# Second attention of a fused two-layer model: decays as products of sigmoids instead of exponentials of summed logarithms, an eighth level in place of a carried state, the convolution read from PSUM, another order

## What was changed

- A decay is now a product of sigmoids. ScalarE takes the tanh of half the logit, GpSimd turns it into the sigmoid, and builds all levels' decays by doubling: each level is kept in a tile of its own, and then the right halves are multiplied by the last column of the left halves. The sums on TensorE, the three bf16 parts, the logarithms and the exponentials are gone.
- The two states are gone. An eighth level, of 4 heads instead of 8 units, carries the first tile to the second, in the scores and in the mixing.
- A token's own product of q and k, and the whole of the first level, come from element products on GpSimd that a matmul with ones sums (3 matmuls of 512 columns); the 16 matmuls of bw with the masked pairs are gone from this part.
- The convolution's taps are read from PSUM; ScalarE makes the first tap from PSUM for every step, with no copy of the projection. VectorE makes the other three.
- Masks of all levels are applied by VectorE from PSUM. VectorE adds levels 1 to 7 to the scores, GpSimd the first one. VectorE scales the right halves of all 8 levels of the mixing, where GpSimd did five of seven.
- In the mixing the results of the three largest levels are copied by ScalarE, and levels 5 and 6 compute only the blocks that are used.
- The order of the work between the levels is new on every engine.

```diff
-    for level in range(NL):
-        half = 1 << level
-        mid = (t // (2 * half)) * 2 * half + half
-        mats.append(np.where(t >= mid, (s >= mid) & (s <= t), (s > t) & (s < mid)))
...
-    IN_BANK = (6, 4, 6, 0)
-    EPS = 1e-5
-    RING = 3
+    FIRST_BANKS = (6, 4, 2, 0)
+    LEVELS = NL + 1
+    MASKED = 5
+    LATE = (6, 7)
+    HALF = P // 2
...
+        decay = sb("decay", [P, U, P])
+        right_decay = sb("right_decay", [P, LEVELS, U, HALF])
+        left_weight = sb("left_weight", [P, NL, U, P])
...
-                def sum_gates(unit, bank, sums):
-                    for part in range(3):
-                        last = nc.tensor.matmul(bank_of(unit % U, bank), g_parts[:, part, unit, :], sums16[:, sums, :],
-                                                start=part == 0, stop=part == 2)
-                    return last
...
+                def own_products(m):
+                    pe.wait_ge(qk_ready, 2 * m + 1)
+                    if m:
+                        pe.wait_ge(right_ready, LEVELS * m)
+                        pe.wait_ge(aT_ready, 2 * m)
+                    else:
+                        pe.wait_ge(conv_step, convolved(3, 0))
+                    for half in range(2):
+                        last = nc.tensor.matmul(c.psum[:, half, :], c.ones, qk[:, units_of(half), :],
+                                                start=True, stop=True)
+                    last.then_inc(own_done, 1)
...
+                def turn_left(n, level, t=0):
+                    pe.wait_ge(left_done, 2 * level_at(n, level))
+                    if level > 1 or t:
+                        pe.wait_ge(left_ready, turn_at(n, level, t) - 1)
+                    for h in range(HG):
+                        v = left_tile[:, h, :] if level == NL else left_weight[:, level, t * HG + h, :]
+                        last = nc.tensor.transpose(slot(h, 2), v, c.ident)
+                    last.then_inc(left_turned, 1)
+                def join(n, level):
+                    pe.wait_ge(pairs_ready, level_at(n, level))
+                    pe.wait_ge(left_ready, turn_at(n, level, 1 if level < NL else 0))
+                    pe.wait_ge(y_scaled_done, LEVELS * n + level)
+                    if level < NL:
+                        for u in range(U):
+                            last = nc.tensor.matmul(slot(u, 3, HALF), left_tok[:, level % 2, u, :],
+                                                    pairs[:, level % 2, u, :], start=True, stop=True)
+                    else:
+                        for h in range(HG):
+                            last = nc.tensor.matmul(slot(h, 3), left_tok[:, level % 2, h, :],
+                                                    of_last(pairs[:, level % 2])[:, h, :], start=True, stop=True)
+                    last.then_inc(y_done, 1)
...
+                def mix_level(n, level):
+                    bank = 2 + level % 2
+                    pe.wait_ge(right_ready, LEVELS * n + level + 1)
+                    if level < 2:
+                        pe.wait_ge(mix_begun, 2 * n + level + 1)
+                    elif level < MASKED + 2:
+                        pe.wait_ge(mix_kept, MASKED * n + level - 1)
+                    else:
+                        pe.wait_ge(late_mix_kept, 3 * n + level - MASKED - 1)
...
+                    for u in range(0 if level == NL else U):
+                        if level < MASKED:
+                            last = nc.tensor.matmul(slot(u, bank, HALF), left_weight[:, level, u, :],
+                                                    right_decay[:, level, u, :], start=True, stop=True)
                         else:
+                            width = 1 << level
+                            for at in range(0, HALF, width):
+                                last = nc.tensor.matmul(
+                                    c.psum[2 * at:2 * at + width, bank, u * width:(u + 1) * width],
+                                    left_weight[:, level, u, 2 * at:2 * at + width],
+                                    right_decay[:, level, u, at:at + width], start=True, stop=True)
+                    last.then_inc(mix_done, 1)
...
+                def step(n):
+                    ahead, ahead2, before = n + 1 < STEPS, n + 2 < STEPS, n > 0
+                    pair(n)
+                    turn_left(n, 1, 0)
+                    if ahead:
+                        project(2, n + 1, 0)
+                    turn_left(n, 1, 1)
+                    if ahead:
+                        project(2, n + 1, 1)
+                    join(n, 1)
+                    turn_left(n, 2, 0)
+                    if before:
+                        turn_output(n - 1, 0)
+                    turn_left(n, 2, 1)
+                    if before:
+                        turn_output(n - 1, 1)
+                    join(n, 2)
+                    turn_left(n, 3, 0)
+                    if ahead:
+                        project(3, n + 1, 0)
+                    turn_left(n, 3, 1)
+                    if before:
+                        project_output(n - 1, 0)
+                    join(n, 3)
+                    turn_left(n, 4, 0)
+                    if before:
+                        project_output(n - 1, 1)
+                    turn_left(n, 4, 1)
+                    if ahead:
+                        project(3, n + 1, 1)
+                    join(n, 4)
+                    turn_left(n, 5, 0)
+                    turn_v(n)
+                    turn_left(n, 5, 1)
+                    if ahead:
+                        decay_logits(n + 1)
+                    join(n, 5)
+                    turn_left(n, 6, 0)
+                    gate_logits(n)
+                    turn_left(n, 6, 1)
+                    pair_tiles(n)
+                    join(n, 6)
+                    turn_left(n, 7)
+                    if ahead:
+                        turn_w(n + 1)
+                    turn_s(n, 0)
+                    join(n, 7)
+                    if ahead2:
+                        project(0, n + 2, 0)
+                    turn_s(n, 1)
+                    if ahead2:
+                        project(0, n + 2, 1)
+                    for t in range(2):
+                        turn_a(n, t)
+                    for t in range(2):
+                        own_mix(n, t)
+                    mix_level(n, 0)
+                    mix_level(n, 1)
+                    if ahead:
+                        turn_bw(n + 1)
+                    mix_level(n, 2)
+                    if ahead2:
+                        project(1, n + 2, 0)
+                    mix_level(n, 3)
+                    if ahead2:
+                        project(1, n + 2, 1)
+                    mix_level(n, 4)
+                    if ahead:
+                        own_products(n + 1)
+                    mix_level(n, 5)
+                    mix_level(n, 6)
+                    if ahead:
+                        next_products(n + 1)
+                    mix_level(n, 7)
+                    outputs(n)
...
+                def first_tap(p, m, part):
...
+                    for h in range(2 * part, 2 * part + 2):
+                        last = nc.scalar.activation(conv[:, p, h, :], head_of(h, first_bank(p, m)), ACT.Copy,
+                                                    scale=conv_all[:, min(w, V), m * HG + h, TAPS - 1:TAPS])
+                    last.then_inc(first_tap_done, 1)
...
+                def copy_decay_logits(m):
+                    act.wait_ge(e_lin_done, m + 1)
+                    if m:
+                        act.wait_ge(right_kept, LEVELS * m)
+                    nc.scalar.activation(of_tiles(decay[:, :, :]), by_tile(c.banks(6, 2, T)), ACT.Copy).then_inc(e_copied, 1)
+                def decay_tanh(m):
+                    act.wait_ge(e_copied, m + 1)
+                    nc.scalar.activation(decay[:, :, :], decay[:, :, :], ACT.Tanh, scale=0.5).then_inc(e_tanh, 1)
...
+                def convolve(p, m, part):
+                    w = ORDER[p]
+                    heads_of = range(2 * part, 2 * part + 2)
+                    done = convolved(p, m, part) - 6
+                    dve.wait_ge(first_tap_done, part_of(p, m, part))
+                    for back in range(1, TAPS):
+                        for i, h in enumerate(heads_of):
+                            if back > 1:
+                                dve.wait_ge(conv_step, done + 2 * (back - 2) + i + 1)
+                            to = conv[:, p, h, back:T]
+                            nc.vector.scalar_tensor_tensor(
+                                to, head_of(h, first_bank(p, m))[:, 0:T - back],
+                                conv_all[:, min(w, V), m * HG + h, TAPS - 1 - back:TAPS - back], to, ALU.mult, ALU.add
+                                ).then_inc(conv_step, 1)
+                def mask_pairs(n, level):
+                    dve.wait_ge(pairs_done, 2 * n + (2 if level == NL else 1))
+                    if level > 2:
```

(165 more changed lines are left out.)

1226 lines of the change are left out of this document (526 added, 700 removed).

## The program it belongs to

```python
q = short_conv(h @ Wq, cq)          # likewise k, v, w
g = jax.nn.log_sigmoid(h @ Wf1 @ Wf2)
beta = jax.nn.sigmoid(h @ Wb)
w = l2norm(w)
def step(carry, xs):                # one token after the other
    Sk, Sv = carry
    q_t, k_t, v_t, w_t, g_t, b_t = xs
    gt = jnp.exp(g_t)
    bw = b_t[:, :, None] * w_t
    Sk = Sk * gt[:, :, None, :] + k_t[..., :, None] * bw[:, :, None, :]
    Sv = Sv * gt[..., None] + bw[..., None] * v_t[:, :, None, :]
    s = jnp.einsum('bhd,bhdm->bhm', q_t, Sk) * SCALE
    a = jax.nn.softmax(s, axis=-1)
    o_t = jnp.einsum('bhm,bhmd->bhd', a, Sv)
    return ((Sk, Sv), o_t)
o = o * jax.lax.rsqrt(jnp.mean(o * o, axis=-1, keepdims=True) + EPS)
o = o * norm_w * jax.nn.sigmoid(gate)
return o.reshape(b, t, -1) @ Wo
```

## Where the time went without the edit

| what | value |
|---|---|
| timed runs | 980.44 and 979.98 us |
| the profiled execution's own time | 969.56 us |
| its span on the slowest core (core 3) | 967.8 us |
| spans of the 8 cores | 954.0 to 967.8 us |
| TensorE busy over the span | 798.0 us, 82% |
| VectorE busy | 533.9 us, 55% |
| ScalarE busy | 356.4 us, 37% |
| GpSimd busy | 320.2 us, 33% |
| granted TensorE clock, share of full, 8 cores | 0.825 to 0.855 |
| first and last of the 4 reciprocals of the softmax's sums, one per step | 572.9 and 859.7 us |

### One profiled run, no edit

One profiled execution on the slowest core, in us unless ns is written; L12 is line 12 of the kernel. 1 busy time (PEld: TensorE's weight loads), 2 busy tenths in 40 slices (PEclk: granted clock), 3 DMA queues, 4 the chain that ended last, 5 costly groups with the idle time before them and its releaser, 6 DMA issues. The chain is left out here.

```text
span 967.8 us, 12609 instructions; the slowest of 8 cores (954.0 to 967.8 us)
## 1 busy us (share of the span) xinstructions
PE 798.0 (82%) x4964; PEld 713.7 (74%) x4964; DVE 533.9 (55%) x883; ACT 356.4 (37%) x796; POOL 320.2 (33%) x180
## 2 busy tenths in 40 slices
PE   5689697998788597777959888999899998983697
PEld 4478695997687496666848788988888797982475
DVE  2886438456673613222598776976569554542221
ACT  1332262255136124221554363435433453412230
POOL 2364315543671430200216234623435323430000
PEclk9876577679678789689879899978887769987699
DMA  7501000200000000400480010301010001002200
GB/s 222 190 0 58 19 1 23 77 1 22 1 1 1 22 1 1 135 8 1 87 226 23 1 34 10 89 2 33 1 33 2 1 1 33 2 1 32 94 1 12
DMA packets 40086, 36.32 MB, mean 38 GB/s; under 512 B 15273, under 2 KB 30460, under 8 KB 40028
## 3 DMA queue, kind: packets, MB, share of 16 engines
q1 hardware_dynamic: 40028, 35.52, 13.4%
HBM read 35.25 MB, written 0.26 MB: 37 GB/s over the span
## 5 line engine op out<-in xcount | busy, mean ns | idle before, releaser
L2362 DVE SCALAR_TENSOR_TENSOR s_act_in<-s_pre,s_conv_all,s_act_in 128x256 f32<-128x256 f32 x144 | 98.1, 740 | 9.8 <-ACT s_act_in L2307 9.2
L1247 POOL TENSOR_TENSOR d_a_level<-d_a_all,square_mats 128x1024 f32<-128x1024 f32 x24 | 61.3, 2564 | 88.1 <-PE psum L756 51.8
L1068 DVE SCALAR_TENSOR_TENSOR d_qkv<-d_pre,d_conv_all,d_qkv 128x256 f32<-128x256 f32 x108 | 89.4, 889 | 1.4 <-POOL d_qkv L1205 0.9
L756 PE MATMUL psum<-d_X,d_a_level 128*128 128x64 f32 x384 | 70.2, 359 | 14.5 <-DVE d_X L1119 13.7
L756 PEld LDWEIGHTS psum<-d_X,d_a_level 128*128 128x128 f32 x384 | 67.4, 272 | 16.5 <-issue 15.3
L1896 PE MATMUL psum<-hT,h_w_in 128*128 128x256 f32 x256 | 63.7, 407 | 0.0
L1968 PE MATMUL psum<-s_pairs_level,s_uj 128*128 128x64 f32 x384 | 54.1, 303 | 8.8 <-DVE s_y_scaled L2385 8.8
L1968 PEld LDWEIGHTS psum<-s_pairs_level,s_uj 128*128 128x128 f32 x384 | 53.0, 221 | 9.5 <-issue 7.8
L1896 PEld LDWEIGHTS psum<-hT,h_w_in 128*128 128x128 f32 x256 | 52.1, 207 | 9.1 <-issue 1.6
L701 PE MATMUL psum<-hT,h_w_in 128*128 128x256 f32 x192 | 54.3, 442 | 5.0 <-ACT d_v_tok L943 3.3
L953 ACT ACTIVATE d_y<-psum 128x256 f32<-128x256 f32 x48 | 18.6, 388 | 99.3 <-PE psum L756 99.3
(11 more groups left out here) (355 smaller groups left out, 1802.8 us busy)
## 6 DMA issues: line engine op xcount, KB each, us to landing
ahead<-L_ffn_routed_w SPq DMA_DIRECT2D x2, 1408.0 KB, 14.9
h_w_in<-L_attn_wq SPq DMA_DIRECT2D x4, 512.0 KB, 4.4
h_w_in<-L_attn_wk SPq DMA_DIRECT2D x4, 512.0 KB, 5.5
h_w_in<-L_attn_wv SPq DMA_DIRECT2D x4, 512.0 KB, 6.3
h_w_o<-L_attn_wo SPq DMA_DIRECT2D x4, 512.0 KB, 4.6
h_w_in<-L_attn_Wk SPq DMA_DIRECT2D x4, 512.0 KB, 6.8
h_w_in<-L_attn_Ww SPq DMA_DIRECT2D x4, 512.0 KB, 5.8
h_w_in<-L_attn_Wq SPq DMA_DIRECT2D x4, 512.0 KB, 4.2
```

Source lines behind the costliest of these rows:

```text
L756: last = nc.tensor.matmul(half_bank(i, 4), a_level[:, level % RING, i, :], pair_halves(X[:, i:i + 1, :], level, 0)[:, 0], start=True, stop ...
L1068: op = nc.vector.scalar_tensor_tensor(to, source, weight, to, ALU.mult, ALU.add)
L1247: nc.gpsimd.tensor_tensor(a_level[:, level % RING, :, :], a_all[:, :, :], c.pair_mask(level).unsqueeze(1).broadcast_to([P, U, P]), ALU.mul ...
L2362: op = nc.vector.scalar_tensor_tensor(to, source, weight, to, ALU.mult, ALU.add)
```

## Forecast, written ahead of the run

The prediction took TensorE to bound the second attention: 980 us minus 35 in four steps (8.5 to 9 each) minus 8 in the first step gives about 937 us, range 903 to 968 in eight cases of ten.

## Timing with the edit

Run time went down by 8.5%.

The kernel after takes 907.54 us (median of 11 runs, 889.26 to 962.23), the kernel before 977.59 us on the same chips (10 runs, 964.91 to 1023.57). The ratio is 0.9149, 95% interval 0.9087 to 0.9211, 8.5% faster. It is formed without the executions in which some cores ran at a lower clock (the others of the kernel after took 889.26 to 893.03 us), and for the same reason core 0 is read from here on in every kernel: in the profile before, cores 2 and 3 had steps of 95.6 us, the other six of 91.5. The profiled execution took 893.03 us.

A forecast was written before the change was run, and what follows sets the result against it.

The forecast's parts named there:

- That TensorE sets the pace: Second attention: TensorE, busy 87.28 and 91.54 us of 100, sets the pace, in steps of 95.6 us.
- What TensorE loses: Second attention, per step: 24 us of TensorE work removed, products with ones and eighth level added, net 12 to 13 less.
- That a third would come back as waits: Second attention: a third of TensorE's net saving returns as new waits beside the softmax, leaving 8.5 to 9 us a step.
- What the removed work is worth: Second attention: gate sums on TensorE counted at 11.3 us a step, plus an estimated 1.8 us at the tile ends.
- The first step: First step of the second attention: VectorE's convolution holds TensorE up; taps straight from PSUM save some 8 us.
- The rival: Second attention: TensorE waits for GpSimd's serial chain every level, steps 100 us or more, kernel about 1,005 us; slower chance 0.09.

## Review

### Why the prediction was right in direction and wrong in size

The main cause of the 8.5% is that the change relieves TensorE together with the engines that stood abreast of it in the levels of the second attention: it takes 18.4 us of TensorE's busy time, 14.4 us of VectorE's and 9.6 us of GpSimd's out of each step, and a step fell by 18.2 us, from 91.5 to 73.3. Relief of TensorE alone is worth nothing in the old kernel: with two thirds of its gate sums left out it took 1.0036 of its time (1.0013 to 1.0058). That VectorE and TensorE both count is shown by runs. That GpSimd was the third is read from waits: those of TensorE for GpSimd rose from 1.3 to 9.4 us in three steps when its gate sums were cut. With two thirds of the sums and two of the four taps left out of the old kernel together a step lost only 5.0 us. No run relieved GpSimd there, and none took the new order of the work alone.

**That TensorE sets the pace.** The forecast took it from 87 to 92 us busy in 100, with VectorE at 72 to 78. This step failed. In the levels VectorE was busy 34.9 of 36.6 us (602.6 to 639.2 us), with TensorE at 32.7, and a mean over 100 us mixed them with phases where VectorE had little to do. With two of the four taps of the convolution left out of the old kernel, nothing else touched, it took 0.9634 of its time and 4.8 us a step less, although TensorE had just as much to do. In the new kernel 29.5 us more of VectorE's work made three steps 22.4 us longer.

**What TensorE loses.** Forecast: 24 us removed a step, 12 added, 12 to 13 net. Measured in rows of core 0: 61.3 / 3 = 20.4 removed (gate sums 37.7, own pairs 6.0, states 9.9, first level 5.7, transposes of k 2.0), 20.6 / 3 = 6.9 added, 13.6 net. The net came out right by two errors that cancel: the first level, forecast at 5 us, was 1.9, and the added work, at 12, was 6.9. An fp32 product was priced at two instructions of 0.3 us, but 288 instructions occupied TensorE for 42.8 us, 0.15 us each, since the next one starts inside the last. The forecast had no term for two savings: levels 5 and 6 of the mixing (the levels run again for the values) compute only the used blocks, and the mixing fell from 43.5 to 34.5 us in three steps, 3.0 a step, of which 1.9 came back when the two levels were computed whole again; and the other products, 1.8 us a step less, at a clock of 0.96 instead of 0.91. 13.6, 3.0 and 1.8 make the 18.4.

**That a third would come back as waits,** 4 us a step. This step failed too, and it is the largest error of the sum. TensorE's idle time was 30.6 us in three steps before and 31.2 after, 0.2 us a step more. One reason is shown, that VectorE had less to do as well: with VectorE alone loaded again, 29.5 us in three steps of the new kernel, TensorE's idle time rose to 40.0 us. The softmax did get a new wait (10.0 us in three steps for the transposes of the scores), but waits elsewhere went.

**What the removed work is worth.** The forecast priced the gate sums at their busy time, whatever stood beside them. In the new kernel that holds for most of it: with 189 such products a step put back, 35.1 us in three steps, the steps grew by 27.1 us. In the old kernel the same products filled TensorE's waits: without two thirds of them its idle time rose by 11.1 us and its granted clock fell from 0.91 to 0.87. After a stretch of 6.1 us with only 2.5 us of work, at 2.4 GHz, the next stretch ran at 0.55, near 1.2 GHz, and 16 instructions of a level took 3.52 us where they had taken 1.90. The Trainium skill says in "TensorE: Matmul & The Clock Gate", part "HAM oscillation — how this bites in real kernels", that a kernel whose matmuls come in short groups with waits for data between them falls back to 1.2 GHz again and again, and pays it in every group; the trace agrees with its 0.55, the waits here being for GpSimd and VectorE. Had the change only removed work from TensorE, this would probably have eaten it.

**The first step.** Forecast: 8 us beside the 35 of four steps, because VectorE's convolution holds TensorE up there. Measured: 13.9 us up to the first reciprocal of the softmax's sums and 6.8 behind the last, 20.7 together, in which the fourth step's share is contained. At 18.2 us for that step 2.5 are left, not 8. The 6.8 go with the clock, granted at 0.93 instead of 0.62, so how much of the 13.9 is the convolution is not isolated. The reason is borne out: before, TensorE stood still for 10.7 us at once until ScalarE had copied a projection, and ScalarE had waited 5.2 us for VectorE's convolution; after, no wait there was over 3.5 us. With the taps read from SBUF again the new kernel took 17.2 us longer up to the first reciprocal and 5.0 us a step. A tap took up to 2350 ns from SBUF and never more than 482 from PSUM, and every slow one ran beside an instruction of GpSimd. The Trainium skill, "GPSIMD Engine Reference", section "1. Specifications", says that GpSimd shares its SBUF interfaces with VectorE and that VectorE's instructions with two SBUF inputs contend with it; the old taps had two and the new ones have one, and the trace agrees. That run also put a copy on ScalarE in front of the taps, so 17.2 and 5.0 are upper bounds for the source alone.

**The rival,** that GpSimd's chain of copies and products would hold every level up and a step take 100 us or more, went with the chance of 0.09 for a slower kernel. It did not come: no wait of TensorE for GpSimd stands in the list of the steps after, its chain runs in the mixing and the first levels, and it is busy 28 us of a 73 us step. Four steps of 100 us instead of 95.6 would have made 998 us, not 1,005, and no row gives the 6.5 us a level that TensorE was said to take.

The sum of the forecast was 43 us (0.956); the ratio is 0.9149, about twice the gain, and the stage was 75.3 us shorter. Per step, 8.5 to 9 us were forecast and 18.2 measured: some 4 us of waits that did not come, 3.0 of blocks and 1.8 at the higher clock that were in no term, and 1 us of net work. The parts put back into the new kernel one by one make 9.0 (gate sums on TensorE), 5.0 (taps) and 1.9 us (blocks) of the 18.2 us a step. Such single losses need not add up, so the 2.3 us left are no measure of the rest, and how the parts share their effect was not isolated.

### What to carry to other kernels

Read busy shares in slices as short as a phase before calling one engine the bound: TensorE at 89% and VectorE at 68% over the steps were both near full in the phase that counts. Removing work from one of several engines that stand abreast can gain nothing, and where the removed work filled waits it also costs clock; here, with work taken from all of them at once, a step fell by as much as TensorE's busy time (18.2 and 18.4 us). And when a tensor operation of VectorE has both inputs in SBUF beside a busy GpSimd, look at its longest time, not its median: 479 against 2350 ns here.

### What the runs showed of the hardware that was not expected

- TensorE's clock can pay back what removed work gives. In the old kernel, 122 bf16 products a step less lowered the granted clock of three steps from 0.91 to 0.87, and with fewer taps from 0.95 to 0.89; 189 such products a step more in the new kernel raised it from 0.96 to 0.98.
- More work on VectorE made TensorE's unchanged instructions dearer: with 64 more operations on VectorE in three steps, 1426 instructions of TensorE took 202.27 us instead of 188.74 for 1425, at a clock of 0.91 instead of 0.96.
- Small blocks cost less of TensorE than whole products even when there are twice as many: in three steps 96 instructions of 32 columns on weights of 32 columns took 2.1 us (0.022 each), 48 of 64 columns on 64 took 3.4 us (0.07), and 243 of 64 columns on weights of 128 columns 29.0 us (0.12).
- The end of a stage can be dear by its clock alone. Behind the last reciprocal of the softmax's sums the same 128 instructions of TensorE were busy 27.7 us at a granted clock of 0.62 in the old kernel, and 18.5 us at 0.92 with two of four taps left out in the steps ahead. In the old kernel itself six cores had the long form there (31.3 us) and two the short one (22.3 us), so what decides between them is open.
- A tap of VectorE with both tensors in SBUF took at most 486 ns while GpSimd did nothing, DMA or not, and up to 2350 ns beside it.
